# Counting edges with one-hot products: groups of three tiles, or parts with groups of six, four and three

## The edit

The tiles are cut into three parts: 384 tiles in groups of six with one-hots 8 wide, 144 in groups of four, 8 wide, and the remaining 255 in groups of three, 12 wide. One-hots are made for eight tiles at once, and their columns lie without gaps. The window's columns that the first tile does not write are cleared by two further products, of the same rows with zeros that lie in the table of counts. GpSimd clears both ends of the table, where VectorE did, and TensorE waits for that. The shared columns have four small buffers of their own in place of eight inside the one-hots. The judgement of the order is made part by part, with more and smaller transfers.

```diff
-T = 4
+T = 8
...
-G = 3
 WG = 32
...
+class Phase:
...
+QJ = 12
+DENSE = Phase(None, 8 * BODY, 6, 8, 0)
+MIDDLE = Phase(DENSE, 3 * BODY, 4, 8, 32)
+WIDE = Phase(MIDDLE, 3 * -(-(TF + 1 - MIDDLE.first - MIDDLE.tiles) // 3), 3, W, 64)
+PHASES = (DENSE, MIDDLE, WIDE)
...
-            for h in range(NH - 1):
-                pool.memset(t.hot[h][:, :].bitcast(F32), 0.0)
...
-            v.wait_ge(baseb, 64)
...
+            v.wait_ge(baseb, 16 * 13)
...
+        zero = lambda n, w: m.counts[:, 0:n, ND - WG:ND - w]
+        shared = [t.shared[:, k, :].unsqueeze(2) for k in range(NSH)]
...
-            def one_hots(r, h):
+            def one_hots(r, h, w):
                 keys = lambda k, n: t.key[k][:, ds(T * r, T)].rearrange("p (q u) -> p q u", u=2).unsqueeze(2)\
-                    .to_broadcast([P, TQ, n * W, 2])
-                iota = lambda n: t.iota[:, 0:n * W, :].unsqueeze(1).to_broadcast([P, TQ, n * W, 2])
-                cols = lambda lo, hi: hot_col[h][:, :, lo:hi, 0:W, :]
+                    .to_broadcast([P, TQ, n * w, 2])
+                iota = lambda n: t.iota[:, 0:n * W, :].rearrange("p (b d) u -> p b (d u)", d=W)[:, :, 0:2 * w].unsqueeze(1)\
+                    .to_broadcast([P, TQ, n, 2 * w])
+                cols = lambda lo, hi: columns(h, w)[:, :, lo:hi, :, :]
...
+                pool.memset(m.counts[:, :, 0:EDGE], 0.0).then_inc(cleared, 1)
+                pool.memset(m.counts[:, :, ND - P:ND], 0.0).then_inc(cleared, 1)
...
+                pe.wait_ge(cleared, 2)
...
-                    at, n = (0, WG) if z == 0 else (off, W)
-                    cols = col(h, u)[:, :, 0:n]
-                    nc.tensor.matmul(win[:, 0:SA, ds(at, n)], row(h, u, 0), cols[:, 0:SA, :],
-                                     start=z == 0, stop=z == G - 1)
-                    nc.tensor.matmul(win[:, SA:SB, ds(at, n)], row(h, u, 0), cols[:, SA:SB, :],
-                                     start=z == 0, stop=False)
-                    nc.tensor.matmul(win[:, SB:NB, ds(at, n)], row(h, u, 1), cols[:, SB:NB, :],
-                                     start=False, stop=z == G - 1).then_inc(mm_done, 1)
...
+                    at = 0 if z == 0 else off
+                    cols = col(h, u, w)
+                    first, final = z == 0, z == ph.size - 1
+                    nc.tensor.matmul(win[:, 0:SA, ds(at, w)], row(h, u, 0), cols[:, 0:SA, :], start=first, stop=final)
+                    if first:
+                        nc.tensor.matmul(win[:, 0:SA, w:WG], row(h, u, 0), zero(SA, w), start=False, stop=False)
+                    nc.tensor.matmul(win[:, SA:SB, ds(at, w)], row(h, u, 0), cols[:, SA:SB, :], start=first, stop=False)
+                    if first:
+                        nc.tensor.matmul(win[:, SA:NB, w:WG], row(h, u, 0), zero(NB - SA, w), start=False, stop=False)
+                    nc.tensor.matmul(win[:, SB:NB, ds(at, w)], row(h, u, 1), cols[:, SB:NB, :],
+                                     start=False, stop=final).then_inc(mm_done, 1)
```

More of the change, by code:

```diff
@@ L40, with __init__ @@
 NH = 3
-G = 3
 WG = 32
-NTG = -(-E // (P * G))
-QJ = 9
-QP = NTG * G // QJ
+BODY = 48
+LOADED = 4
+NSH = 4
 EDGE = 32
[L47 to L53, removed]
+HOT = T * (W * (SB + TB) + 2 * P)
+SLOTS = 4
+class Phase:
+    def __init__(self, before, tiles, size, width, at):
+        self.first = before.first + before.tiles if before else 0
+        self.group = before.group + before.groups if before else 0
+        self.off = before.off + before.groups * (before.size - 1) if before else 0
+        self.tiles, self.size, self.width = tiles, size, width
+        self.groups = tiles // size
+        self.bodies = tiles // BODY
+        self.body = BODY // size
+        self.left = self.groups - self.bodies * self.body
+        self.rows = slice(at, at + -(-tiles // QJ))
+        self.judged = self.rows.stop - self.rows.start
+QJ = 12
[3 more added lines that the diff above has]
+PHASES = (DENSE, MIDDLE, WIDE)
+NTG = WIDE.group + WIDE.groups
+NOFF = WIDE.off + WIDE.groups * (WIDE.size - 1)
+QP = WIDE.rows.stop
 class Steps:
@@ L130, in edge_tables @@
         row = room(NT)[0:1, :]
-        here, ahead, top, width, jump, inside = (room(QJ)[0:QP, :] for _ in range(6))
-        gtop = room(QJ // G)[0:QP, :]
+        rests = room(3 * QJ + 4)[0:QP, :]
+        here, ahead, top = (rests[:, k * QJ:(k + 1) * QJ] for k in range(3))
+        gtop = rests[:, 3 * QJ:]
+        width, jump, inside = (room(QJ)[0:QP, :] for _ in range(3))
         worst = room(2)[0:QP, :]
@@ L183, in _ @@
             sp.dma_start(row, ends_d[0:1, :]).then_inc(baseb, 16)
+            sp.wait_ge(zeroed, 3)
+            end = WIDE.first + WIDE.tiles - QJ
             for k, lo, v in ((0, 0, here), (0, 1, ahead), (1, 0, top)):
-                sp.dma_start(v, ends_d[k, lo:lo + QP * QJ].rearrange("(p j) -> p j", j=QJ)).then_inc(baseb, 16)
+                for p, n, at in [(ph.rows.start, ph.tiles // QJ, ph.first) for ph in PHASES] + [(QP - 1, 1, end)]:
+                    sp.dma_start(v[p:p + n, :], ends_d[k, at + lo:at + lo + n * QJ].rearrange("(p j) -> p j", j=QJ))\
+                      .then_inc(baseb, 16)
         @block.gpsimd
@@ L190, in _ @@
             pool.memset(m.identb[:, :], 0.0).then_inc(zeroed, 1)
-            pool.wait_ge(zeroed, 2)
+            pool.memset(rests, 0.0).then_inc(zeroed, 1)
+            pool.wait_ge(zeroed, 3)
             pool.affine_select(out=m.ident[:, :], in_=m.ident[:, :], compare_op=ALU.not_equal, fill=1.0,
@@ L229, in _ @@
                  .then_inc(ready, 1)
-            v.wait_ge(baseb, 64)
-            g3 = lambda a: a.rearrange("p (g u) -> p g u", u=G)
-            reach = float(W - 1)
+            v.wait_ge(baseb, 16 * 13)
+            by_group = lambda a, ph: a[ph.rows, :].rearrange("p (g u) -> p g u", u=ph.size)
             s.done(v.tensor_tensor(width, top, here, op=ALU.subtract))
             s.done(v.tensor_tensor(jump, ahead, here, op=ALU.subtract))
-            s.done(v.tensor_tensor(g3(inside), g3(here),
-                                   g3(here)[:, :, 0:1].to_broadcast([QP, QJ // G, G]), op=ALU.subtract))
@@ L238, in _ @@
-            s.link(v.tensor_reduce(gtop, g3(top), axis=AX.X, op=ALU.max))
-            s.done(v.tensor_tensor(gtop, gtop, g3(ahead)[:, :, G - 1], op=ALU.subtract))
-            s.link(v.tensor_tensor(width, width, jump, op=ALU.max))
-            s.link(v.scalar_tensor_tensor(width, inside, float(W - 1 - (WG - W)), width,
-                                          op0=ALU.add, op1=ALU.max))
-            s.link(v.tensor_single_scalar(width, width, -reach, op=ALU.add))
+            for ph in PHASES:
+                n = QJ // ph.size
+                s.done(v.tensor_tensor(by_group(inside, ph), by_group(here, ph),
+                                       by_group(here, ph)[:, :, 0:1].to_broadcast([ph.judged, n, ph.size]),
+                                       op=ALU.subtract))
+                s.done(v.tensor_reduce(gtop[ph.rows, 0:n], by_group(top, ph), axis=AX.X, op=ALU.max))
@@ new lines, in _ @@
+            s.wait()
+            for ph in PHASES:
+                n = QJ // ph.size
+                s.done(v.tensor_tensor(gtop[ph.rows, 0:n], gtop[ph.rows, 0:n], by_group(ahead, ph)[:, :, ph.size - 1],
+                                       op=ALU.subtract))
+            s.link(v.tensor_tensor(width, width, jump, op=ALU.max))
+            for ph in PHASES:
+                s.done(v.scalar_tensor_tensor(width[ph.rows, :], inside[ph.rows, :],
+                                              float(ph.width - 1 - (WG - ph.width)), width[ph.rows, :],
+                                              op0=ALU.add, op1=ALU.max))
@@ L244, in _ @@
+            s.wait()
+            for ph in PHASES:
+                s.done(v.tensor_single_scalar(width[ph.rows, :], width[ph.rows, :], -float(ph.width - 1), op=ALU.add))
+            s.wait()
             s.link(v.scalar_tensor_tensor(width, jump, -1.0, width, op0=ALU.mult, op1=ALU.max))
@@ L247, in _ @@
             v.tensor_reduce(worst[:, 0:1], worst, axis=AX.X, op=ALU.max).then_inc(judged, 1)
[L248 to L251, removed]
+            for ph in PHASES:
+                rows = row[:, ph.first:ph.first + ph.tiles].rearrange("p (g u) -> p g u", u=ph.size)
+                n = ph.size - 1
+                s.done(v.tensor_copy(t.gbase[0:1, ph.group:ph.group + ph.groups], rows[:, :, 0]))
+                s.done(v.tensor_tensor(t.off[0:1, ph.off:ph.off + ph.groups * n].rearrange("p (g u) -> p g u", u=n), rows[:, :, 1:],
+                                       rows[:, :, 0:1].to_broadcast([1, ph.groups, n]), op=ALU.subtract))
             s.done(v.tensor_single_scalar(badf[:, 1:2], row[:, 0:1], float(-(EDGE - 1)), op=ALU.add))
@@ L315, in count_edges, with columns @@
         NB = SB + TB
-        hot_col = [q[:, 0:T * WG * NB].rearrange("p (q b d u) -> p q b d u", q=TQ, d=WG, u=2) for q in hot]
```

(109 more changed lines are left out.)

## The computation

```python
src = randint(key2, (100000,), 0, 3125)
dst = (3125 * uniform(key3, (100000,)) ** 2.0).astype(int32)      # then sorted
...
deg = jnp.maximum(segment_sum(ones, dst, 3125), 1.0)
x = layernorm(x + L0(x, ..., src, dst, edge_type_500))   # segment_sum((x[src] + rel[type]) @ W, dst)
x = layernorm(x + L1(x, edge_index, ...))                # attention over the edges
x = layernorm(x + L2(x, ..., src, dst))                  # segment_sum(x[src], dst) @ W
x = layernorm(x + L3(x, edge_index, ...))                # two rounds of segment_sum
```

## Baseline

| what | before |
|---|---|
| median of 3 runs | 2254.03 us (2253.2 to 2254.8) |
| the profiled execution's own time | 2254.46 us |
| its span in the trace | 2252.7 us |
| TensorE busy in the span | 2001.0 us (89%) |
| VectorE busy | 1747.2 us (78%) |
| ScalarE busy | 1487.4 us (66%) |
| first and last matmul of counting (L442, L446) | 33.1 us and 350.5 us |

### One profiled run, no edit

The page is one execution under the profiler, slowest core; times in us unless marked ns, Lnnn a source line. Parts: engine busy times, 40 slices in busy tenths (PEclk is TensorE's granted clock), DMA queues, the critical chain, the costliest instruction groups (busy, mean ns, idle before and its releaser), DMA issues. The chain is left out here.

```text
span 2252.7 us, 40377 instructions
## 1 busy us (share of the span) xinstructions
PE 2001.0 (89%) x13171; PEld 980.8 (44%) x13172; DVE 1747.2 (78%) x2466; ACT 1487.4 (66%) x2155; POOL 473.2 (21%) x488
## 2 busy tenths in 40 slices
PE   4888888998599999999989798888888896999998
PEld 3555554666355555555532222222222221454545
DVE  7999994898477777777779999999999997542222
ACT  4998884665587788888878787878878785100000
POOL 3554452111011111111110202049202011310000
PEclk9999999999799999999989999999999999999999
DMA  0000002566600000000044444444444442100000
GB/s 23 0 0 0 0 0 81 174 233 227 176 8 12 8 12 8 12 9 11 8 109 117 113 120 113 121 113 117 113 117 113 117 113 68 28 1 1 1 10 20
DMA packets 278738, 147.76 MB, mean 66 GB/s; under 512 B 175251, under 2 KB 274345, under 8 KB 278594
## 3 DMA queue, kind: packets, MB, share of 16 engines
q1 hardware_dynamic: 276108, 144.60, 23.0%
q10 hardware_dynamic: 2486, 1.26, 0.2%
HBM read 103.40 MB, written 42.38 MB: 65 GB/s over the span
## 5 line engine op out<-in xcount | busy, mean ns | idle before, releaser
L1675 DVE SCALAR_TENSOR_TENSOR counts<-counts,att_a 128x1792 f32<-128x1792 f32 x263 | 530.6, 2063 | 24.6 <-ACT counts L1646 24.6
L1646 ACT ACTIVATE counts<-ps 128x896 f32<-128x896 f32 x526 | 453.8, 915 | 107.2 <-PE ps L1573 106.1
L1573 PE MATMUL ps<-att_q,att_k 99*128 99x448 bf16 x1400 | 337.2, 365 | 27.2 <-issue 24.6
L1582 PE MATMUL ps<-counts,att_v 128*32 128x448 f32 x2104 | 258.0, 563 | 40.9 <-DVE counts L1675 12.2
L499 ACT ACTIVATE counts<-ps 128x899 f32 x261 | 246.6, 945 | 42.3 <-PE ps L446 41.4
L1573 PEld LDWEIGHTS ps<-att_q,att_k 99*128 99x128 bf16 x1400 | 110.1, 99 | 355.9 <-issue 166.4
L1427 DVE CUSTOM_DVE_ANT_1 counts<-ps,counts 128x768 f32<-128x768 f32 (+1 forms) x200 | 194.9, 974 | 77.1 <-ACT counts L1393 71.7
L1427 DVE CUSTOM_DVE_ANT_0 max_rise<-ps,max_rise 128x768 f32<-128x768 f32 (+1 forms) x200 | 194.8, 974 | 75.0 <-ACT max_rise L1393 64.8
L619 PE MATMUL ps<-counts 128*128 128x512 bf16 (+1 forms) x1050 | 207.7, 359 | 18.4 <-DVE counts L687 18.4
L638 ACT ACTIVATE ch_aggt<-ps 128x512 f32<-128x512 f32 (+1 forms) x21 | 11.6, 552 | 300.1 <-PE ps L619 300.1
L442 PE MATMUL ps<-hot 128*128 128x192 bf16 (+1 forms) x523 | 159.0, 322 | 56.5 <-ACT hot L502 47.3
(11 more groups left out here) (235 smaller groups left out, 3227.8 us busy)
## 6 DMA issues: line engine op xcount, KB each, us to landing
att_k<-keys SPq DMA_DIRECT2D x175, 198.0 KB
att_v<-values SPq DMA_DIRECT2D x175, 128.0 KB
counts_turned<-counts SPq DMA_DIRECT2D x25, 784.0 KB, 4.9
att_a<-counts_turned SPq DMA_DIRECT2D x175, 112.0 KB
max_q<-queries SPq DMA_DIRECT2D x25, 192.0 KB, 3.0
att_q<-queries SPq DMA_DIRECT2D x24, 173.2 KB
queries<-fl_cuts SPq DMA_DIRECT2D x24, 128.0 KB
keys<-fl_cuts SPq DMA_DIRECT2D x24, 128.0 KB
```

The source lines that it names most:

```text
L1573: last = nc.tensor.matmul(m.bank[2 * (n % NS) + z][:, 0:CW], k[i][:, 2 * h + z, :], q[:, 2 * h + z, :], start=True, stop=True)
L1582: last = nc.tensor.matmul(m.bank[2 * NS + d % 2][VW * z:VW * (z + 1), 0:CW], vv[d // 2 % DG][:, head, :], quad[(2 * SB * c + d) % NQ][:, z ...
L1646: nc.scalar.activation(e[n % NE][:, :, :], m.ps[:, 2 * (n % NS):2 * (n % NS) + 2, 0:CW], ACT.Exp).then_inc(exped, 1)
L1675: v.scalar_tensor_tensor(w, w, FINITE, a[i % DG][:, :].unsqueeze(1).to_broadcast([P, 4, CW]), op0=ALU.min, op1=ALU.mult).then_inc(weighed, 1)
```

## Expected

TensorE was to bound the counting stage: groups at 134, 49 and 98 us plus some 15 of offset loads, 296 for 316. With a start about 3 us later, net about 17 less: 2237 us, between 2204 and 2259.

## Timing with the edit

Change in run time: +2.9%.

The changed kernel takes 2318.89 us (median of 4 runs) beside 2253.61 us before, a ratio of 1.0286 (95% interval 1.0269 to 1.0302). It is 65 us slower.

A forecast was written before the change was run, and what follows sets the result against it.

The forecast's parts named there:

- sum for the counting stage: Counting stage: groups of six, four and three plus offset loads make 296 us in place of 316.
- TensorE as the engine that sets the pace: Counting stage: VectorE falls to about 250 us, ScalarE to about 200, neither bounds it all, and TensorE takes over.
- some 15 us: Counting stage: time allowed for TensorE's offset loads, added to the time of the groups.
- groups of six, four and three: Counting stage on TensorE: 2.1, 1.35 and 1.15 us a group, together 134, 49 and 98 us.
- eight tiles 8 wide: VectorE's one-hots in the counting stage: 3904 elements a round, an estimated 2.2 us.
- the issue of the matmuls: TensorE, counting: an added tile's three matmuls start 0.12 us apart, bound by issue, so narrower one-hots give nothing there.
- The forecast's way to a slower end: Counting: all 2719 matmuls cost 0.12 us of issue, stage some 330 us, kernel 2270; chance of slower overall 0.17.
- The start: Before counting: about 3 us later, as TensorE waits for GpSimd's clears and eight tiles of one-hots.

## Review

### Why the prediction was wrong

**The main cause.** The kernel became 65 us slower because the loads of the tiles' offsets into TensorE's registers rose from 36.5 to 92.5 us in all, while TensorE became the engine that sets the pace of counting. With only the size of these loads changed, so that each starts at a multiple of four values, they took 41.6 us and the changed kernel 2265.3 us for 2318.9. With loads of ten values in place of sixteen they took 82.9 us for 36.5 in the kernel before, and it 2290.3 us for 2255.0.

**The step that failed.** The forecast was 2237 us, from a sum for the counting stage of 296 us, with TensorE as the engine that sets the pace. That engine was rightly named, but the offset loads stood in the sum with "some 15 us", for which no reason was given. They took 92.5 us, 1.6 of them ahead of the first matmul. At the price of loads that start at a multiple of four it would have been 41.6 us, so some 27 us of the miss were a price that the kernel before already showed, and some 51 us came from the change's loads of 15, 10 and 6 values. The rest of the sum came out, in part by luck: groups of six, four and three were put at 134, 49 and 98 us, 281 in all. The measured parts less their loads are 141, 50 and 92 us, 283 in all, so that two errors of 6 to 7 us cancel.

**Where the loads stood before.** The loads were in the trace of the kernel before, but most of their time stood there under another name. TensorE's idle time ahead of a group's first matmul was put down to ScalarE's copies (47.3 us in 32 waits), and each of the 33 loads, 36.5 us in all, lies in one of TensorE's gaps. The load at 102.4 us, in the source view of the kernel before:

```profile
L430 PEldq TENSOR_LOAD <-off x1: 1103/1103/1103, 102.4 to 102.4; - x1
```

and the matmuls around it, in the timeline of TensorE:

```profile
102.23 0.20 PE L446 MATMUL ps<-spare 128*128 128x48 bf16 x1
103.70 0.40 PE L442 MATMUL ps<-hot 128*128 128x512 bf16 x1 [1.27 <-ACT hot L502]
```

The load fills the time from 102.4 to 103.5 us, most of the gap that is called a wait for ScalarE. What the loads cost there was not measured by itself; VectorE, busy 311.77 of 316 us, set the pace, which leaves little for them. When they were made 46 us longer in all, 35 us of that reached the time. Once the change cut VectorE's work, each load stopped TensorE for its full length (3.65 us idle for a load of 3.57), and with the aligned loads 51 us less of them took 54 us off the time.

**What a load costs.** The durations fit one reading. A load that starts at a multiple of four values takes fours together: 16 values 1.11 us, 20 values 1.37 us, 12 values 0.85 us, so about 0.26 us a four. Left-over values, and all values of a load that starts elsewhere (two or three past a multiple of four in these runs), go one by one at about 0.24 us: 15 values 3.57 us, 10 values 2.41 us, 6 values 1.47 us; 15 values from an aligned start took 1.58 us. The change takes the offsets of three groups of six (15 values) or five groups of four (15) at once, so that two loads in three start off a multiple of four. The page "Runtime: NRT & Kernel Launch" of the Trainium skill, section "Instruction fetch mechanics", gives about 200 ns a register for a register load even in bulk; its section "Terms" has such loads come from HBM, while these read one of the kernel's own tiles. The trace comes near it for values taken singly, 3.57 us for 15 or 238 ns each, and not for an aligned load: 1.11 us for 16, 69 ns each.

**Where the gain went, beyond the loads.** VectorE's work did fall as forecast: eight tiles 8 wide take 2.24 us for a forecast 2.2. But the shorter one-hots cannot be used, because each matmul of an added tile needs a step of the sequencer, which hands the engine its instructions, for the register in its address, and these steps follow one another every 0.12 us however few columns a matmul has. The forecast had this pace right, as the issue of the matmuls. With offsets fixed in the program, which leaves the sums in other columns and drops both the register steps and the loads, the quickest group of six took 1.03 us in place of 1.99, and the kernel 2195.4 us. That is 60 us under the kernel before, the gain that fewer groups and one-hots would give if TensorE had neither the loads nor the steps; at least 28 us of what that run saves are the steps'.

**The rivals.** The forecast's way to a slower end was the number of matmuls, 2719 for 2349, if each cost 0.12 us. It did come out slower, but not for that: without the 370 products with zeros the changed kernel took 2316.9 us, 2 less. Nor was it TensorE's clock. In the part with groups of six it was granted at 0.68 of full speed, between its levels of 1.2 and 2.4 GHz, but within the changed kernel groups of six without a load took 2.11 us at 0.50 (34 groups) and 2.07 at 1.00 (6 groups). And with the aligned loads, where that clock was 0.78, this part fell by 39.6 us, 38.4 of which are the loads.

**The start.** It was forecast 3 us later and was 6.5. GpSimd's clears, for which TensorE now waits, took 0.87 and 3.19 us and ended at 37.5 us. The first offset load came behind them, from 37.8 us on, and took 1.6. The timeline of GpSimd after:

```profile
33.51 0.87 POOL L450 MEMSET counts<- 128x928 bf16 x1 [28.07 <-issue]
34.32 3.19 POOL L451 MEMSET counts<- 128x3712 bf16 x1
```

**What stays open.** With aligned loads the kernel is still 10 us slower than before. Its first matmul is 5.6 us late and its stage 7.3 us longer, the rest 3 us shorter. In the stage its loads take 4.8 us more than before; what the register steps add to that was not measured by itself.

### What to carry to other kernels

Before work is taken off the engine that sets the pace, add up everything that the next engine does, its sequencer too: register loads and register steps are in no busy time, and a wait put down to another engine may be one of them. Where TensorE loads registers inside a loop, let every batch start at a multiple of four values and be a multiple of four long; this was measured for this engine and this table alone. Fewer columns in a matmul whose address is held in a register gain nothing once its register step is the longer.

### What the runs showed of the hardware that was not expected

The cost of a register load depends on where it starts: the same 15 values took 1.58 us from a multiple of four and 3.57 us from elsewhere. A matmul with a register in its address costs TensorE's sequencer a step each 0.12 us; behind a long matmul the matmuls themselves can start closer, 0.06 to 0.10 us apart, but a group of six took 1.99 us at the least, and 1.03 with fixed addresses. And a granted clock of 0.50 in place of 1.00 lengthened a group of six by 0.04 us only, since these steps, not the columns, set its length.
